# A fused convolution, attention and recurrence kernel: exponentials no longer added on GpSimd, and a new order of instructions and waits

### What does this kernel compute?

```python
def deform(x, W, b):          # x: group-normalised
    off = conv3x3(x, W) + b   # two offsets per pixel and channel
    coords = clip(off + grid)
    return bilinear_samples(x, coords)
def attention(t):             # t: tokens, layer-normalised
    att = softmax(einsum('bsd,btd->bst', t, t) / sqrt(32))
    return einsum('bst,btd->bsd', att, t)
def recurrence(t, W, V, gamma, beta):   # t: tokens, layer-normalised
    wx = batch_norm(t @ W.T) * gamma + beta
    y = 0
    for s in range(256): y = sigmoid(wx[:, s] + y @ V.T); out[:, s] = y
x = x + deform(group_norm(x), ...)
t = tokens(x)
t = t + attention(layer_norm(t))
t = t + recurrence(layer_norm(t), ...)
```

### What does the change do?

`add_exponentials` and its buffer are gone, and `row_sums` multiplies both halves of the exponentials of every quad. The lists of calls of TensorE, VectorE and ScalarE are reordered. Where an instruction waits for several semaphores, the order of the waits is changed, and some waits that an earlier one covers are left out. A helper `fill` is defined and is not called.

```diff
-            def add_exponentials(q, i):
-                pool.wait_ge(exp_done, 2 * q + i + 1)
-                pool.tensor_tensor(ex_sum[:, q, 2 * i:2 * i + 2, :], ex[q][:, 2 * i:2 * i + 2, 0, :],
-                                   ex[q][:, 2 * i:2 * i + 2, 1, :], ALU.add).then_inc(exp_added, 1)
...
-            add_exponentials(0, 0)
-            add_exponentials(0, 1)
-            add_exponentials(1, 0)
-            add_exponentials(1, 1)
-            add_exponentials(2, 0)
-            add_exponentials(2, 1)
...
             def row_sums(q):
-                if q < QUADS - 1:
-                    pe.wait_ge(exp_added, 2 * q + 2)
-                    halves = [ex_sum[:, q]]
-                else:
-                    pe.wait_ge(exp_done, 2 * q + 2)
-                    halves = [ex[q][:, :, f, :] for f in range(2)]
+                pe.wait_ge(exp_done, 2 * q + 2)
+                halves = [ex[q][:, :, f, :] for f in range(2)]
...
+            def fill(n, bank):
+                for _ in range(n):
+                    pe.matmul(bank[:, 0:512], warm[:, 0:P], warm[:, :], start=True, stop=True)
...
             outer_sums(15)
-            scores(1, 1)
+            row_sums(0)
             centre(0, 3)
-            row_sums(0)
-            attend(0)
-            variance(0, 3)
             scores(2, 0)
             scores(2, 1)
             row_sums(1)
+            variance(0, 3)
+            attend(0)
+            row_sums(2)
             attend(1)
             tokens(3)
             centre(1, 0)
             scores(3, 0)
             scores(3, 1)
-            row_sums(2)
+            variance(1, 0)
             attend(2)
-            centre(1, 1)
-            variance(1, 0)
             row_sums(3)
             attend(3)
+            centre(1, 1)
+            centre(1, 2)
             variance(1, 1)
-            centre(1, 2)
             centre(1, 3)
             variance(1, 2)
             variance(1, 3)
...
             for i, (k, s) in enumerate(steps[1:], 1):
-                pe.wait_ge(inputs_laid, i)
                 for c in range(CHAINS):
                     pe.wait_ge(state_done[c], i)
+                    if c == 0:
+                        pe.wait_ge(inputs_laid, i)
                     recurrent(i, k, s, c).then_inc(pre_ready[c], 1)
...
             def products(slot, i):
-                dve.wait_ge(dist_done[0], slot + 1)
                 dve.wait_ge(inner_ready, 2 * slot + i + 1)
+                if i == 0:
+                    dve.wait_ge(dist_done[0], slot + 1)
...
-            double_spread()
             group_sums(0)
             group_centre(0)
...
             coordinates(0)
+            double_spread()
             clip_coordinates(0)
...
             add_samples(3)
             reciprocals(0)
+            reciprocals(1)
             scale_attention(0)
+            normalise(0, 3, n1[:, 3, :])
             add_residual(0)
-            normalise(0, 3, n1[:, 3, :])
             split_tokens(3)
-            reciprocals(1)
             scale_attention(1)
+            reciprocals(2)
             add_residual(1)
-            reciprocals(2)
             scale_attention(2)
```

More of the change, by code:

```diff
@@ L142, in conv_attn_rnn_kernel @@
         ex += [hats[:, n].rearrange("p k h b m -> p (k h b m)").rearrange("p (b h t) -> p b h t", b=QB, h=2) for n in (1, 2)]
-        ex_sum = sb("ex_sum", [P, QUADS - 1, QB, T])
         rden = sb("rden", [P, QUADS, T])
@@ L257, in conv_attn_rnn_kernel @@
         exp_done = sem("exp_done")
-        exp_added = sem("exp_added")
         den_ready = sem("den_ready")
@@ L365, in _ @@
             store_part(sp, 1, 0)
-            sp.wait_ge(out_stored, STORES)
             sp.wait_ge(again_made, 1)
             flag = sp.value_load(again[0:1, 0:1], min_val=0, max_val=1)
+            sp.wait_ge(out_stored, STORES)
             with sp.If(flag != 0):
@@ L491, in distances @@
             def distances(slot, k):
+                act.wait_ge(spread_ready[k], slot + 1)
                 if slot == 0:
                     act.wait_ge(hatmid_made, 1)
-                act.wait_ge(spread_ready[k], slot + 1)
                 if slot >= HBUF:
@@ L519, in exponentials @@
             def exponentials(q, i):
-                if q == 0:
+                act.wait_ge(score_ready, 2 * q + i + 1)
+                if q == 0 and i == 0:
                     act.wait_ge(inner_ready, 2 * SLOTS)
-                if q >= 2:
+                if q == 2 and i == 0:
                     act.wait_ge(prod_done, 2 * SLOTS)
-                act.wait_ge(score_ready, 2 * q + i + 1)
                 act.activation(ex[q][:, 2 * i:2 * i + 2, :, :].rearrange("p b h t -> p (b h t)"), pair[i][:, :],
                                ACT.Exp, scale=float(C) ** -0.5).then_inc(exp_done, 1)
+            sort_weights()
             group_squares(0)
-            sort_weights()
             group_squares(1)
@@ L534, in _ @@
             copy_columns(1)
-            copy_images(0)
             copy_weights()
@@ L538, in _ @@
             distances(0, 1)
+            copy_images(0)
+            copy_images(1)
             distances(0, 0)
-            copy_images(1)
             distances(1, 1)
+            high_halves(1)
             distances(1, 0)
             distances(2, 1)
-            high_halves(1)
             distances(2, 0)
@@ L547, in _ @@
             distances(3, 0)
-            high_halves(2)
             distances(4, 1)
@@ L551, in _ @@
             distances(5, 1)
+            high_halves(2)
+            distances(6, 1)
             distances(5, 0)
-            distances(6, 1)
             distances(7, 1)
@@ L560, in _ @@
             distances(9, 1)
+            distances(8, 0)
             root(0, 0)
             distances(10, 1)
-            distances(8, 0)
+            distances(9, 0)
             distances(11, 1)
+            distances(10, 0)
+            distances(12, 1)
             copy_tokens(0)
-            distances(9, 0)
+            distances(11, 0)
             squares(0, 1)
-            distances(12, 1)
-            distances(10, 0)
             distances(13, 1)
-            distances(11, 0)
             root(0, 1)
@@ L574, in _ @@
             distances(14, 1)
+            copy_tokens(1)
             distances(13, 0)
-            copy_tokens(1)
+            squares(0, 2)
             distances(15, 1)
-            squares(0, 2)
             distances(14, 0)
@@ L582, in _ @@
             exponentials(0, 0)
-            copy_tokens(2)
             exponentials(0, 1)
             exponentials(1, 0)
+            copy_tokens(2)
             exponentials(1, 1)
+            exponentials(2, 0)
             squares(0, 3)
+            exponentials(2, 1)
             root(0, 3)
-            exponentials(2, 0)
-            exponentials(2, 1)
+            squares(1, 0)
             copy_tokens(3)
-            squares(1, 0)
             exponentials(3, 0)
             exponentials(3, 1)
+            root(1, 0)
             squares(1, 1)
-            root(1, 0)
+            squares(1, 2)
             root(1, 1)
-            squares(1, 2)
             squares(1, 3)
@@ L723, in spread_coords @@
                 q = slot // OCTS
-                pe.wait_ge(low_done, q + 1)
                 if slot == 0:
+                    pe.wait_ge(xc_done, 4 - 2 * k)
                     pe.wait_ge(spread_made, 5)
                     pe.wait_ge(spread_doubled, 1)
-                    pe.wait_ge(xc_done, 4 - 2 * k)
                 else:
                     pe.wait_ge(dist_done[k], slot)
+                if slot % OCTS == 0:
+                    pe.wait_ge(low_done, q + 1)
                 for i in range(2 - k):
@@ L737, in inner_sums @@
             def inner_sums(slot):
-                pe.wait_ge(hat_done, slot + 1)
-                pe.wait_ge(xb_done, slot + 1)
                 if slot == 0:
+                    pe.wait_ge(hat_done, 1)
                     pe.wait_ge(xs_done, 1)
                     pe.wait_ge(wvt_done, 1)
+                    pe.wait_ge(xb_done, 1)
                 else:
                     pe.wait_ge(prod_done, 2 * slot)
+                    pe.wait_ge(hat_done, slot + 1)
+                if slot in (1, SLOTS // 2):
+                    pe.wait_ge(xb_done, SLOTS // 2 if slot == 1 else SLOTS)
                 for half in range(2):
@@ L763, in outer_sums @@
                     pe.wait_ge(coord_added, 1)
+                pe.wait_ge(prod_done, 2 * slot + 2)
                 if o == 0 and q >= 1:
@@ L766, in outer_sums @@
                 for j in range(QB):
-                    if j % 2 == 0:
-                        pe.wait_ge(prod_done, 2 * slot + j // 2 + 1)
                     ins = pe.matmul(RB[j * C:(j + 1) * C, 0:T].rearrange("p (h m) -> p h m", h=2),
@@ L774, in centre @@
             def centre(i, q):
+                pe.wait_ge(t_done[i], q + 1)
                 if i == 0 and q == 0:
@@ L785, in centre @@
                     pe.wait_ge(exp_done, 2 * QUADS)
-                pe.wait_ge(t_done[i], q + 1)
```

(166 more changed lines are left out.)

### Where does the old version spend its time?

One profiled execution on the slowest core, in us unless ns is written; L12 is line 12 of the kernel. 1 busy time (PEld: TensorE's weight loads), 2 busy tenths in 40 slices (PEclk: granted clock), 3 DMA queues, 4 the chain that ended last, 5 costly groups with the idle time before them and its releaser, 6 DMA issues.

```text
span 124.5 us, 3259 instructions
## 1 busy us (share of the span) xinstructions
PE 108.1 (87%) x1290; PEld 55.3 (44%) x1290; DVE 91.4 (73%) x190; ACT 75.8 (61%) x124; POOL 26.1 (21%) x53
## 2 busy tenths in 40 slices
PE   5979799999999999899989999984998769766750
PEld 2426663633333443444444455452444439555630
DVE  6259996566776698888789595599967987775671
ACT  4004652788878569987997659492626780666630
POOL 7883377081000000000000006926000001000000
PEclk9999999999999999999999999998559999999998
DMA  0457100000000000000000000000000000000034
GB/s 6 124 121 114 27 8 3 0 3 0 5 0 5 0 0 5 3 0 5 0 5 5 0 5 0 0 0 5 0 3 0 0 5 0 0 0 0 0 84 90
DMA packets 8183, 1.97 MB, mean 16 GB/s; under 512 B 7912, under 2 KB 7912, under 8 KB 8168
## 3 DMA queue, kind: packets, MB, share of 16 engines
q1 hardware_dynamic: 7640, 1.63, 6.4%
q10 hardware_dynamic: 528, 0.13, 0.5%
HBM read 1.23 MB, written 0.52 MB: 14 GB/s over the span
## 4 chain that ended last, share of the span: by engine, by line
PE 54%; issue 20%; DVE 9%; POOL 7%; ACT 7%; POOLq 1%; DVEq 0%; ACTq 0%
PE inner_bank L751 13%; PE pair_banks L717 11%; PE sum_norm_banks L707 7%; PE sum_norm_banks L769 6%; PE pair_banks L1022 5%; POOL spread L396 3%; PE pair_banks L813 2%; POOL ex_sum L433 2%; ACT ys L610 2%; PE sum_norm_banks L790 2%; DVE gn_sum L1100 2%; PE sum_norm_banks L794 2%; DVE gn_sq L1109 1%; DVE prod L1185 1%; DVE xn L1104 1%
## 5 line engine op out<-in xcount | busy, mean ns | idle before, releaser
L500 ACT ACTIVATE hats<-pair_banks,hat_mid 128x1024 f32<-128x1024 f32 x32 | 35.0, 1114 | 8.0 <-PE pair_banks L717 8.0
L1185 DVE SCALAR_TENSOR_TENSOR prod<-hats,inner_bank 128x512 f32<-128x512 f32 x32 | 20.5, 683 | 7.4 <-ACT hats L500 3.3
L751 PE MATMUL inner_bank<-hats,xb 32*32 32x256 f32 x512 | 17.5, 380 | 0.8 <-DVE prod L1185 0.8
L1178 DVE TENSOR_SCALAR hats<-hats 128x1024 f32<-128x1024 f32 x16 | 11.1, 694 | 3.9 <-ACT hats L500 3.9
L707 PE MATMUL sum_norm_banks<-xc,conv_wt 128*128 128x512 f32 x24 | 12.4, 619 | 0.0
L433 POOL TENSOR_TENSOR ex_sum<-xb 128x512 f32<-128x512 f32 x2 | 2.5, 1270 | 47.1 <-ACT xb L525 47.1
L717 PE MATMUL pair_banks<-high,spread 32*128 32x256 f16 (+1 forms) x96 | 12.2, 310 | 0.2
L751 PEld LDWEIGHTS inner_bank<-hats,xb 32*32 32x32 f32 x512 | 7.9, 104 | 9.6 <-issue 6.0
L717 PE MATMUL pair_banks<-low,spread 32*128 32x256 f16 (+1 forms) x96 | 11.7, 303 | 0.0
L769 PE MATMUL sum_norm_banks<-prod,sum 128*32 128x256 f32 x128 | 10.2, 391 | 0.0
L1367 DVE TENSOR_SCALAR pair_banks<-sum_norm_banks,gmv,bscale 128x256 f32<-128x256 f32 x13 | 7.1, 551 | 3.7 <-ACT ys L610 1.8
(11 more groups left out here) (176 smaller groups left out, 180.0 us busy)
## 6 DMA issues: line engine op xcount, KB each, us to landing
xr<-in_x_dram SPq DMA_DIRECT2D x2, 256.0 KB
xt<-in_x_dram SPq DMA_DIRECT2D x8, 64.0 KB, 2.5
out_dram<-result SPq DMA_DIRECT2D x3, 128.0 KB, 2.1
wc<-in_L_conv_W_dram SPq DMA_DIRECT2D x2, 72.0 KB, 5.3
out_dram<-result ACTq DMA_DIRECT2D x1, 128.0 KB, 2.6
cb<-in_L_conv_b_dram SPq DMA_DIRECT2D x4, 0.1 KB, 3.0
w_nat<-in_L_ffn_W_dram SPq DMA_DIRECT2D x4, 4.0 KB, 1.7
v_nat<-in_L_ffn_V_dram SPq DMA_DIRECT2D x4, 4.0 KB, 1.6
```

The source lines that it names most:

```text
L500: act.activation(hats[:, slot % HBUF, k, :, :, :].rearrange("p h b m -> p (h b m)"), pair[1 - k][:, :], ACT.Abs, bias=hat_mid[:, 0:1]).the ...
L751: ins = pe.matmul(G[i][outs, :].rearrange("p (h b m) -> p h b m", h=2, b=2)[:, :, half, :], xb[rows, slot, j, :, :].rearrange("p c r -> p ...
L1178: dve.tensor_scalar(h, h, 1.0, 0.0, ALU.subtract, ALU.min).then_inc(hat_done, 1)
L1185: dve.scalar_tensor_tensor(out=prod[:, slot % 2, i].rearrange("p h b m -> p h (b m)"), in0=hats[:, slot % HBUF, 0, :, 2 * i:2 * i + 2, :]. ...
```

### How fast was the old version?

| what | value |
|---|---|
| median of 3 runs | 125.52 us (125.42 to 129.53) |
| the profiled execution's own time | 126.32 us |
| its span on the core | 124.5 us |
| TensorE busy | 108.1 us (87%) |
| VectorE busy | 91.4 us (73%) |
| ScalarE busy | 75.8 us (61%) |
| GpSimd busy | 26.1 us (21%) |
| granted TensorE clock, mean | 0.969 |

### Faster or slower?

New time over old: 0.992, so faster.

The changed kernel takes 124.34 us (median of 20 runs, 123.36 to 125.16), the kernel before 125.34 us beside it. The ratio is 0.992, with a 95% interval of 0.9894 to 0.9947: about 1.0 us faster, where 4.2 us were forecast. The profiled execution took 124.39 us, its span is 122.0 us. The profile of before is of an execution of 126.32 us, about 1 us above that kernel's median, so differences between the two profiles flatter the change by about 1 us.

A forecast was written before the change was run, and what follows sets the result against it. A hand-off in the attention, not an engine's total, was taken to bound the kernel. Gains of 3.1 us (attention), 0.3 (gather) and 0.8 (doubling and waits) sum to 4.2 us, giving 121.3 us, range 118.6 to 123.9.

The forecast's parts named there:

- Moving the doubling of the spread and the latest waits ahead: Start and recurrent steps: moving these ahead was priced together as a gain of 0.8 us, called a guess.
- The gather: Gather: TensorE busy for all of 32 to 50 us, its matmuls unchanged, so a new order gains only 0.3 us.
- The attention: Attention: 1.8 us from cast and subtraction plus 2.2 from the clock, less 0.9 for row sums, net 3.1 us.
- The row sums: Attention: three quads take sixteen matmuls, not eight, 0.64 us more each, 1.9 in all, about 0.9 on the path.
- The rival way: Attention or second norms: new TensorE pause, clock loss some 3 us, row sums 1.9, gather 1 slower; about 129 us; slower 0.05.
- 2.2 to 2.9 us to the clock: Attention, 85 to 92 us: 2.9 us lost to the lowered clock, of which 2.2 us counted as gain.

### Why was the prediction wrong?

The main cause of the small result is a cost that the prediction did not have: the new order of the start. VectorE was made to wait for the convolution's bias, which lands at 10.8 us, before it sums the second half of the input, and TensorE's next call was the one that needs that sum. This move of `grid_points`, the call that waits for the bias, does not stand in the account of the change above. TensorE stood still for 4.51 us, the granted clock fell to about 0.5 of full speed until 18 us, and the first product came at 30.1 instead of 25.7 us. With the whole start put back and all else as changed the kernel took 120.06 us against 124.34: 4.3 us. With only the bias wait put back it took 121.59 us, 2.75 us less; with only TensorE's order in the start put back 123.25 us, 1.1 us less. Without this loss the change would have been worth about 5.3 us (125.34 less 120.06) and the forecast, 121.3 us, would have been 1.2 us too high.

Point by point:

- "Moving the doubling of the spread and the latest waits ahead" was priced as a gain of 0.8 us over the start and the recurrent steps. This is the step that failed: for the start a gain stood in the sum, and the measured effect was a loss of 4.3 us. Moving the doubling, one call of VectorE, did let the sums begin sooner: the first sum starts 0.4 us earlier (6.79 against 7.23 us). But the same edit put a wait for a late transfer ahead of work that was ready, and the forecast had no term for that. In the recurrence, whose steps the same item covers, the gap between the sigmoid and TensorE's next step fell from 0.14 to 0.04 us, where TensorE now waits first for the sigmoid and only then for the inputs. From one chain to the other (before, then after; start us, duration us):

```profile
108.43 0.14 issue
108.56 0.47 PE pair_banks L1022 x2
...
109.06 0.38 ACT ys L610
```

```profile
107.58 0.04 issue
107.63 0.50 PE pair_banks L1013 x2
...
108.15 0.38 ACT ys L597
```

  A step takes 0.95 us (106.68 to 107.63, two starts of TensorE) in place of 1.01 us (108.56 to 109.57). From the scale of the batch norm to the first matmuls of the last pass that are followed by transposes that is 0.6 us (103.93 to 114.25 us in place of 105.72 to 116.63), most of it given back before the flag: the last result is now added ahead of the agreement check, and the whole recurrence gains 0.1 us. What remains is at the end, where 1.8 us instead of 2.4 lie between the flag and the end of the span. The parts of this gain that belong to the order of the waits, to the left-out waits and to the moved flag read were not tried one by one.

- The gather, the sampling between the first and the last product on VectorE: "its matmuls there stay the same, so a new order of them gives little: 0.3 us". The term was mis-sized ninefold: this stage became 2.7 us shorter. A TensorE that is busy throughout was taken for one at its peak. The two kinds of spread read different rows of the array (k = 0 the coordinates on partitions 0 to 63, k = 1 those on 64 to 127), and side by side a pair takes about 0.56 us, where each alone takes 0.54. They also write to different PSUM buffers; no run tells that from the rows. The changed order has 14 such pairs, the old one 6. Parting the 14 pairs by a tiny matmul made the kernel 5.4 us slower than the same tiny matmul ahead of them, 0.39 us a pair; eight more pairs at that rate make 3.1 us, an estimate, near the 2.7 measured; what the reordered waits added or took there was not tried alone. The Trainium skill, "TensorE: Matmul & The Clock Gate", section "Packing small matmuls", says that matmuls on different 32-row groups of the array run at the same time. The trace agrees: a pair took 0.56 us, and 0.66 us with a tiny matmul ahead of it, against 1.18 us with the same matmul inside it.

- The attention: 3.1 us net were forecast. The mechanism is confirmed: with GpSimd's additions gone, the cast took 0.28 us in place of 1.24, the subtraction 0.43 in place of 1.37, TensorE's pause of 1.81 us went, and the clock over 85 to 92 us rose from 0.58 to 1.00. The size was off: taken out alone from the kernel before, the additions were worth 1.5 us (123.96 us, ratio 0.988), and the new order of the attention 0.3 us more by the traces. The forecast took its sum from one profiled execution that was 1 us slower than the kernel's median; that this microsecond lay in the attention is likely, as that execution's mean clock was 0.969 and that of most others 0.976 to 0.981, but not shown. The row sums were priced too high: the sixteen matmuls of one take 1.07 us where eight took 0.64, which is 0.43 us more for each quad and not 0.64. The Trainium skill, "GPSIMD Engine Reference", section "Specifications", says that GpSimd shares its interfaces to SBUF, the on-chip memory, with VectorE and that there is contention with VectorE's instructions that read two SBUF inputs or run in a two-port mode. The trace agrees for the subtraction, which has two such inputs: it took 1.37 us beside GpSimd and 0.42 to 0.43 us without. That the cast runs in a two-port mode no run here shows; its 1.24 us beside GpSimd would fit.

- The rival way, that the new order leaves TensorE a pause in which the clock falls, came true in kind, but in the start, where the prediction did not look, and not in the attention or the second norms, where the clock stayed at 1.00. The time of about 129 us that the prediction gave for it does not follow from its own terms: by its figures the kernel before already lost 2.2 to 2.9 us to the clock, so a loss that only moves adds less than 1 us, and the terms give about 126 to 127 us.

In sum, by runs: the additions' removal -1.5 us; the new order behind the start -3.9 us (120.06 with the start put back, against 123.96 with the additions gone and every order as before), of which the traces put 2.8 in the gather (47.0 against 49.8 us) and about 1.1 in the attention's order, the recurrence and the end; the new start +4.3 us. Together they give -1.1 us, beside the measured -1.0. The measured time lies 3.0 us above the forecast: a loss of 4.3 us that it did not have and about 1.3 us less from the attention than it counted, against about 2.4 us from the gather that it did not see.

### What carries over to other kernels?

When a list of calls is reordered, read for every moved call the wait it brings with it and what stands behind it on the same engine: a wait for a late transfer placed ahead of work that was ready cost 2.75 us here, and the reordered start as a whole 4.3 us. On TensorE, order matmuls of few rows so that neighbours read different rows of the array and write different buffers, as the pairs here did, and do not read a fully busy engine as one with no room. Take the sizes of a sum from an execution near the median, above all where the sum holds time lost to the clock.

### What did the runs show of the hardware that was not expected?

Two sets of 32-row matmuls that read different rows of TensorE and write different PSUM buffers took 0.56 us side by side, where one set alone takes 0.54 us, and a single-column matmul over all rows between them undid it (1.18 us, against 0.66 us with the same matmul ahead of them).

A pause of 4.51 us in TensorE's work (8.35 to 12.86 us) went with a granted clock of 0.50 to 0.51 from 12 to 18 us (the lower level, 1.2 of 2.4 GHz); in one execution with a pause of 2.02 us the clock stayed at 1.00, and in one with a pause of 2.36 us it fell to 0.56 over 15 to 18 us.
